# One-core vision-text network: four-head mixes in column quarters, full-row scores, and odd read products of the scan on GpSimd

**Trace summary.** The page is one execution under the profiler, slowest core; times in us unless marked ns, Lnnn a source line. Parts: engine busy times, 40 slices in busy tenths (PEclk is TensorE's granted clock), DMA queues, the critical chain, the costliest instruction groups (busy, mean ns, idle before and its releaser), DMA issues. The chain is left out here.

```text
span 1005.6 us, 14138 instructions
## 1 busy us (share of the span) xinstructions
PE 660.7 (66%) x4088; PEld 449.8 (45%) x4089; DVE 657.7 (65%) x1303; ACT 357.9 (36%) x703; POOL 256.4 (25%) x255
## 2 busy tenths in 40 slices
PE   5915544566687660599991468888850059999990
PEld 5811112222343340376670337777750036666660
DVE  6851316989898779677774755464479955555554
ACT  2110436544451353332222323334362533333332
POOL 3126005545451102144430400000010103333310
PEclk9955556999999575699996668999955569999996
DMA  9000005000000541011114746000090301111105
GB/s 331 8 10 7 0 0 236 0 0 0 1 0 1 219 149 21 17 60 56 55 40 92 159 109 180 14 12 9 1 334 9 155 11 42 43 37 38 41 20 128
DMA packets 44375, 66.53 MB, mean 66 GB/s; under 512 B 19892, under 2 KB 37028, under 8 KB 42148
## 3 DMA queue, kind: packets, MB, share of 16 engines
q1 hardware_dynamic: 36676, 48.40, 15.7%
q0 software_dynamic: 5376, 12.85, 4.3%
q10 hardware_dynamic: 2272, 4.63, 1.5%
HBM read 54.37 MB, written 11.21 MB: 65 GB/s over the span
## 5 line engine op out<-in xcount | busy, mean ns | idle before, releaser
L1432 POOL DMA_INDIRECT y_rows<-e_y,slot_row x56 | 55.3, 988 | 175.9 <-DVE e_y L1547 175.9
L672 POOL TENSOR_TENSOR gated_input<-gate,input_gain 128x656 f32<-128x656 f32 x48 | 75.5, 1572 | 91.0 <-ACT gate L656 84.3
L1517 ACT ACTIVATE e_mh<-e_mt 128x384 f16<-128x384 f32 x112 | 49.0, 488 | 120.2 <-PE e_mt L1488 120.2
L1467 PE MATMUL e_y_ps<-wt,e_mh 128*128 x336 | 86.9, 326 | 3.0 <-DVE e_ml L1578 1.5
L2106 DVE TENSOR_REDUCE at_peak<-at_banks 82x2 f32<-82x456 f32 x96 | 55.8, 624 | 45.0 <-PE at_banks L1877 44.5
L1468 PE MATMUL e_y_ps<-wt,e_ml 128*128 x336 | 82.4, 246 | 0.0
L1915 PE MATMUL at_banks<-at_e,at_v 114*128 114x164 f32 x384 | 80.8, 318 | 1.2 <-ACT at_e L2056 1.2
L695 DVE TENSOR_TENSOR_SCAN state<-decay,driven_ps 128x656 f32<-128x656 f32 x48 | 73.0, 1520 | 6.1 <-DVE driven_ps L685 2.8
L1561 DVE SCALAR_TENSOR_TENSOR e_m<-e_up,e_sg 128x384 f32<-128x384 f32 x56 | 31.2, 558 | 62.1 <-ACT e_sg L1512 62.1
L660 ACT ACTIVATE decay<-ln_delta,a_tanh_bias 128x656 f32<-128x656 f32 x48 | 40.3, 840 | 76.6 <-DVE state L695 76.6
L750 PE MATMUL y_ps<-read_state,ident 128*128 128x328 f32 x192 | 64.1, 458 | 1.4 <-DVE read_state L701 1.4
(11 more groups left out here) (352 smaller groups left out, 1694.1 us busy)
## 6 DMA issues: line engine op xcount, KB each, us to landing
spare<-in_packed SPq DMA_DIRECT2D x4, 1728.0 KB, 8.8
wt<-in_packed SPq DMA_DIRECT2D x4, 1728.0 KB, 13.1
spare<-in_packed SPq DMA_DIRECT2D x4, 1152.0 KB, 9.5
wt<-in_packed SPq DMA_DIRECT2D x4, 1152.0 KB, 11.8
patchT<-in_patches SPq DMA_DIRECT2D x6, 720.0 KB, 9.9
spare<-y_rows SPq DMA_DIRECT2D x16, 240.0 KB
b_up<-in_L_ffn_b SPq DMA_DIRECT2D x1, 3072.0 KB, 11.4
tok_w_raw<-in_L_tok_w ACTq DMA_DIRECT2D x6, 480.0 KB, 9.2
```

Source lines behind the costliest of these rows:

```text
L672: nc.gpsimd.tensor_tensor(W[:, j], R[:, j % 2], G[:, unit_cols(u)], ALU.mult).then_inc(gated, 1)
L1467: nc.tensor.matmul(y_ps[:, 0:2 * D], mh[:, s, c * P:(c + 1) * P], w, start=c == 0, stop=False)
```

**Timings so far.**

| | before |
|---|---|
| median of three runs | 1007.1 us |
| profiled execution, its own time | 1007.35 us |
| span of its trace | 1005.6 us |
| PE busy | 660.7 us, 66% |
| PE weight loads | 449.8 us, 45% |
| VectorE busy | 657.7 us, 65% |
| ScalarE busy | 357.9 us, 36% |
| GpSimd busy | 256.4 us, 25% |
| first and last scan start (line 695) | 161.8 and 320.7 us |
| first and last exponential start (line 2056) | 603.5 and 725.1 us |

**Task.**

```python
# state scan (16 states, 192 channels)
A_bar = (1 + half) / (1 - half)              # half = 0.5 * delta * A
Bx = sqrt(delta) * B_sel / (1 - half) * 0.5 * (x + x_prev)
all_h = associative_scan(a * h + b over time, (A_bar, Bx))
y = sum_n(C_sel * all_h) + D_param * x

# attention (12 heads of 16, 64 bank keys beside 164 own keys)
qkv = x @ qkv_w.T + qkv_b
k_full = concat([k, bank_k]); v_full = concat([v, bank_v])
scores = q @ k_full.T / sqrt(16)
out = softmax(scores) @ v_full
h = h + out
```

**Modification.** In the scan ScalarE copies C of every odd step out of PSUM into `c_kept`, and GpSimd multiplies the odd states by it; VectorE keeps the even read products. PE waits for that copy instead of the read product before it spreads C again, and adds an odd read state two steps later. The first unit is unrolled, and the other two have their first four states ahead of the loop.

In attention a score covers both halves of one head instead of one half of two heads, the maxima are double buffered and found 13 pairs of heads ahead of the mixes, and the values have 32 columns to a head, so that four heads' mixes write four quarters of the partitions of one bank. Key slots are four instead of three and are cleared by GpSimd instead of being filled by DMA; the loads of the next experts' weights are issued inside the loop over batches instead of ahead of it. The output is turned and finished a half at a time. Scan:

```diff
+                    if j % 2 == 0 and not is_start(u, k):
+                        keep_c(i - 3, twin(u, k, j) - 2, u == 0 and k == 1 and j == 0)
+                def keep_c(i, h, first):
+                    act.wait_ge(c_ready, i + 1)
+                    if not first:
+                        act.wait_ge(read_odd, h)
+                    nc.scalar.activation(two(CS[:]), pc[:, :, 0:PIECE], ACT.Copy).then_inc(c_kept, 1)
...
+                    if j % 2 == 0 and not is_start(u, k):
+                        read_twin(i - 3, twin(u, k, j) - 2, u == 0 and k == 1 and j == 0)
+                def read_twin(i, h, first):
+                    pool.wait_ge(state, i + 1)
+                    pool.wait_ge(c_kept, h + 1)
+                    if not first:
+                        pool.wait_ge(summed_odd, h)
+                    nc.gpsimd.tensor_tensor(CH[:, 1], H[:, 1], CS[:], ALU.mult).then_inc(read_odd, 1)
...
-                    dve.wait_ge(c_ready, i + 1)
-                    if not is_start(u, k) or j >= 2:
-                        dve.wait_ge(summed, i - 1)
-                    nc.vector.tensor_tensor(two(CH[:, s]), two(H[:, s]), pc[:, :, 0:PIECE],
-                                            ALU.mult).then_inc(read, 1)
+                    if s == 0:
+                        dve.wait_ge(c_ready, i + 1)
+                        if not is_start(u, k) or j >= 2:
+                            dve.wait_ge(summed, twin(u, k, j))
+                        nc.vector.tensor_tensor(two(CH[:, 0]), two(H[:, 0]), pc[:, :, 0:PIECE],
+                                                ALU.mult).then_inc(read, 1)
...
-                    pe.wait_ge(read, i + 1)
+                    pe.wait_ge(c_kept if s else read, twin(u, k, j) + 1)
```

Attention:

```diff
-        v = [sb(f"v{s}", [KT, 2 * VW + P]) for s in range(2)]
+        v = [sb(f"v{s}", [KT, 2, HEADS, VCOLS]) for s in range(2)]
...
-            sp.dma_start(kz[0][:, :, 0:SEQ], key_fill).then_inc(keys_filled, 16)
-            for par in range(2):
-                rows = slice(64 * par + 3 * HD, 64 * par + 4 * HD)
-                zeros = key_fill[0:HD].rearrange("p n t -> p (n t)").unsqueeze(1)
-                sp.dma_start(q[rows].rearrange("p m t -> p (m t)").rearrange("p (a c) -> p a c", a=4),
-                             zeros.broadcast_to([HD, 4, HEADS * SEQ])).then_inc(q_zeroed, 16)
+            for s in range(SLOTS_K):
+                sp.dma_start(kz[s][SHIFT:SHIFT + 4].rearrange("p a n k -> p (a n k)"), ones_rows).then_inc(ones_k_in, 16)
...
-                half, pair = divmod(g, PAIRS)
-                c = slice(b * SEQ + half * HALF, b * SEQ + (half + 1) * HALF)
-                for j in range(2):
-                    last = nc.tensor.matmul(score_ps[0:HALF, g % 2, j * KEYS:(j + 1) * KEYS], q[:, pair, c],
-                                            kz[b % 3][:, 2 * pair + j, :], start=True, stop=True)
+                pair, par = divmod(n, 2)
+                for half in range(2):
+                    c = slice(b * SEQ + half * HALF, b * SEQ + (half + 1) * HALF)
+                    last = nc.tensor.matmul(score_ps[0:HALF, par, half * KEYS:(half + 1) * KEYS], q[0:ROWS, pair, c],
+                                            kz[s][0:ROWS, par, pair, :], start=True, stop=True)
...
-                last = nc.tensor.matmul(out, v[s][:, c], e[:, i % RING, w], start=first and t == 0,
-                                        stop=end and t == 1)
+                for r in range(4):
+                    last = nc.tensor.matmul(oT[VCOLS * r:VCOLS * (r + 1), g * SEQ:(g + 1) * SEQ],
+                                            v[b % 2][:, t, 4 * g + r, :],
+                                            e[:, (4 * k + r) % SLOTS_E, t * SEQ:(t + 1) * SEQ],
+                                            start=t == 0, stop=t == 1)
...
+            for i in range(2 * LEAD):
+                score(i)
+                if i == HEADS + 1:
+                    turn_peaks(0)
+                if i == HEADS + 3:
+                    make_v(0, 0)
+                    make_v(0, 1)
+                if HEADS + 4 <= i < HEADS + 7:
+                    project(2, (i - HEADS - 4,))
+                if HEADS + 7 <= i < HEADS + 10:
+                    project(3, (i - HEADS - 7,))
             score_turned(0)
             score_turned(1)
...
+            for j in range(PAIRS * BATCH):
+                b, p = divmod(j, PAIRS)
+                more = j + LEAD < PAIRS * BATCH
+                if p == 0 and b + 1 < BATCH:
+                    turn_peaks(b + 1)
+                if j + 2 < PAIRS * BATCH:
+                    score_turned(j + 2)
+                if more:
+                    score(2 * (j + LEAD))
...
+                if p % 2:
+                    mix(j // 2, 0)
+                if more:
+                    score(2 * (j + LEAD) + 1)
```

More of the change, by code:

```diff
@@ L623, in all_steps @@
             def all_steps(eng, step):
[L626 to L630, removed]
+                for k in range(STATES // 4):
+                    for j in range(4):
+                        step(0, k, j)
+                for u in range(1, UNITS):
+                    for j in range(4):
+                        step(u, 0, j)
+                    with eng.Fori(1, STATES // 4 - 1) as k:
                         for j in range(4):
@@ L637, in number, with twin @@
                 return u * STATES + 4 * k + j
+            def twin(u, k, j):
+                return u * STATES // 2 + 2 * k + j // 2
             def is_start(u, k):
-                return u == 0 and isinstance(k, int) and k == 0
+                return u == 0 and k == 0
             def unit_cols(u):
@@ L748, in step @@
                         spread(pb, u + 1, j - 2, b_ready)
[L749 to L752, removed]
+                    if s == 0:
+                        add_read(0, False)
+                    elif not (isinstance(k, int) and k == 0 and j == 1):
+                        add_odd(twin(u, k, j), False)
+                        if final and j == 3:
+                            add_odd(twin(u, k, j) + 1, True)
                     if final and j == 3 and u < UNITS - 1:
@@ L755, in step, with add_read, add_odd @@
                         open_sum()
+                def add_read(s, last_of_unit):
+                    for g in range(2):
+                        last = nc.tensor.matmul(py[:, g, 0:PIECE], ident[:], CH[:, s, g * PIECE:(g + 1) * PIECE],
+                                                start=False, stop=last_of_unit)
+                    last.then_inc(summed_odd if s else summed, 1)
+                def add_odd(h, last_of_unit):
+                    pe.wait_ge(read_odd, h)
+                    add_read(1, last_of_unit)
                 def open_sum():
@@ L1612, in attention @@
     QKM = 3
-    RING = 3
+    SLOTS_K = 4
+    SLOTS_E = 8
+    LEAD = 2 * PAIRS + 1
+    ROWS = 6 * HD
+    SHIFT = ROWS
     with ExitStack() as ctx:
@@ L1694, in attention @@
         banks = ctx.enter_context(nc.psum_tensor("at_banks", [P, 8, 512], F32))
-        st = [banks[:, s, :] for s in range(RING)]
-        oT = [banks[:, 3 + s, :] for s in range(2)]
+        st = [banks[:, s, :] for s in range(4)]
+        oT = banks[:, 4, :]
         fin = banks[:, 5, :]
         score_ps = banks[:, 6:8, :]
-        v_ps = banks[:, 7, :]
         block = ctx.enter_context(nc.Block())
[L1701 to L1709, removed]
         def tokens(b):
@@ L1740, in spread_k @@
[L1740 to L1748, removed]
+                for i in places:
+                    for par in range(2):
+                        at = 3 * HD * par + HD * i
+                        src = spread[(0, 1, 0)[i], 0:D, c].rearrange("(m a j) t -> j a m t", a=2, j=HD)
+                        sp.dma_start(q[at:at + HD, :, c], src[:, par]).then_inc(q_in[g], 16)
@@ new lines, in spread_k @@
+            def spread_k(b, places):
+                s = b % SLOTS_K
+                if b < SLOTS_K:
+                    sp.wait_ge(cleared_k, b + 1)
+                for i in places:
+                    for par in range(2):
+                        at = 3 * HD * par + HD * i
+                        src = spread[(0, 0, 1)[i], D:2 * D, tokens(b)].rearrange("(m a j) t -> j a m t", a=2, j=HD)
+                        sp.dma_start(kz[s][at:at + HD, par, :, 0:SEQ], src[:, par]).then_inc(k_in[s], 16)
@@ L1783, in _ @@
-            spread_k(2)
-            shift_to_q(0)
[L1785 to L1788, removed]
+            store_hi(0)
+            store_lo(0)
+            sp.wait_ge(stored_hi[0], 16)
+            spread_q(0, (0, 2))
+            spread_k(0, (0, 1))
+            sp.wait_ge(stored_lo[0], 16)
+            spread_q(0, (1,))
+            spread_k(0, (2,))
+            store_hi(1)
+            spread_k(1, (0, 1, 2))
@@ new lines, in _ @@
+            store_lo(1)
+            sp.wait_ge(stored_hi[1], 16)
+            sp.wait_ge(stored_lo[1], 16)
+            spread_q(1, (0, 1, 2))
+            spread_k(2, (0, 1, 2))
+            shift_to_q(0)
```

(229 more changed lines are left out.)

286 lines of the change are left out of this document (122 added, 164 removed).

**Predicted.** VectorE was taken to bound the scan and PE attention; 1007 us minus 15 us (scan) minus 27 us (attention: 20 loop, 7 prologue) gave 965 us, 8 in 10 between 942 and 988.

**After the run.** The kernel now needs 3.4% less time.

| | before | after |
|---|---|---|
| median of the runs | 1007.47 us (4 runs, 1006.93 to 1008.11) | 972.41 us (4 runs, 970.31 to 977.52) |
| ratio after / before | | 0.9659, 95% interval 0.9619 to 0.9700 |
| span of the profiled execution | 1005.6 us | 968.5 us |
| first to last scan start | 161.8 to 320.7: 158.9 us | 160.4 to 315.1: 154.7 us |
| attention's first instruction to its last addition | 553.4 to 728.9: 175.5 us | 549.8 to 692.2: 142.4 us |

Of the 37.1 us by which the spans differ, 33.1 us lie in attention, and 3.6 us had been gained when attention starts. The forecast was 27 us from attention and 15 us from the scan.

What follows compares the result with a forecast made beforehand.

Steps and rivals of the forecast that it cites:

- half of the mix cost goes: Attention's loop: 32-column weights and four heads in four quarters remove half the mix cost, 35 us; 20 us counted from the loop.
- the prologue is 7 us shorter: Attention before its loop: zero fills by DMA and two projections leave the path, 7 us less.
- 24 read products leave VectorE: Scan: every second read product goes to GpSimd, 24 times 0.84 is 20 us, minus 5 us for waits: 15 us less.
- The way to the other side: Scan and attention: GpSimd's product stretches, narrow mixes serialize, long lead delays the first exponential: 1015 us; slower given 0.06.

**Why the forecast was near: one term too large, one too small.**

- **The total.** Forecast 965 us with 942 to 988; measured 972.4 us. The sum was near by luck, as two errors of opposite sign met: the scan gave 2.6 instead of 15 us and attention 33.1 instead of 27 us in the profiled executions.
- **The main cause of the measured gain: four heads' mixes run side by side in four quarters of PE's columns.** A steady batch of attention's loop took 16.0 us before and 12.0 us after; over eight batches that makes some 32 of the 35.1 us measured. With everything changed except that three of four heads were sent to one quarter, a batch took 14.6 us and the kernel 991.1 us (one run); eight mix records then took 0.96 us instead of 0.42. So the running side by side is worth at least 2.6 of the 4.0 us of a batch, and 18.7 us of the kernel's time. Making the weights 128 columns wide again as well added only 0.3 us a batch (14.9 us; the kernel 996.9 us, one run). The remaining 1.1 us belong to the rest of attention's change, such as the new order of the scores and their lead; no run takes these apart.
- **The forecast's step that half of the mix cost goes, 35 us in eight batches, and that the loop gains 20 us by it.** The mechanism and the 35 us held, but the loop gained more than 20 us, mostly through a part of the change that the forecast had put at nothing there. From the start of one group to the next on PE, the 48 mix records of a batch took some 7.2 us of 16.0 before (0.60 us for four), not the forecast 9 of 15, and 2.5 us after (0.42 us for eight), an estimate of 37 us in eight batches. The loop shortened by 34.1 us from first to last exponential (121.6 to 87.5). Of this the narrow mixes, against wide ones in the same loop, are worth 2.9 us a batch or 23 us in eight, near the forecast 20; the other 1.1 us a batch, 9 us in eight, come from the rest of attention's change. VectorE's reduces did not become the limit: PE's matmuls did not wait for them in the new loop. PE was busy 20.9 of 25 us, and its longest wait was for ScalarE's exponential, 9.0 us of 67.
- **The forecast's step that the prologue is 7 us shorter.** Wrong. The first score did come 8.1 us earlier after attention's start, but the first exponential came at 50.3 us instead of 50.1. The shifts of batch 0 are issued to their DMA from 587.6 us and land 2.1 to 2.6 us later, yet the first transposed scores start at 599.55: PE has first to make the scores of 26 heads instead of 12 and the last two projections, and it ends by waiting for the low part of the last projection:

```profile
597.62 0.87 PE L1941 MATMUL at_banks<-at_kz,at_q 96*82 96x228 f16 x4 [0.24 <-DVE at_peak L2187]
599.55 0.75 PE L1969 MATMUL at_banks<-at_q,at_kz 100*114 100x164 f16 x8 [1.06 <-DVE at_qk_lo L2169]
```

- **The forecast's step that 24 read products leave VectorE, so that the scan is 15 us shorter after 5 us for waits.** Wrong by size, and the reason was missed. The work left VectorE as counted (24 products of 0.84 us) and GpSimd's product cost 1.57 us as counted, but the trace shortened by only 4.1 us from first to last scan and 2.6 us with the end of the last unit, and the scan's part of the change alone left the kernel at 1005.9 us against 1006.4 (10 and 13 runs). One buffer for the odd product tied VectorE, PE and GpSimd into a loop of 5.89 us a pair where VectorE's work is 5.56, and the later last product made two unit ends 2.5 us longer and the third 1.6 us. With two buffers in turn the kernel took 964.2 us instead of 972.4, and the scan with its last end was 13.0 us shorter than before the change, close to the forecast 15. The forecast had checked each engine's sum of work, but not the chain of buffers between them.
- **The way to the other side,** that GpSimd's product would stretch beside VectorE, did not occur: 1572 ns in the changed kernel, as its gated product before, and the scan stayed at 1520 ns. The mixes did not run one after another either (0.42 us a group, where one quarter for three heads took 0.96), and the longer lead cost the prologue's gain but did not delay the first exponential (50.3 us against 50.1). The Trainium skill ("SBUF — State Buffer", SBUF: two separate sides) says that when a VectorE operation with two SBUF inputs meets a GpSimd one that reads SBUF, the one that starts first keeps the other waiting for its whole length; the VectorE operations inside a unit each have one operand in PSUM, and the unchanged durations agree.
- **Left open:** which of attention's other edits has the remaining 1.1 us of a batch, and whether the scan's part alone gained anything: its trace shows 2.0 us less from the first scan to the end of the last unit, and the medians differ by 0.5 us, with an interval that holds both nothing and 2.0 us.

**What to carry to other kernels.**

Where several small products share the same kind of input and each fills only part of PE's columns, give each its own quarter of the output partitions and issue them one after another: the busy time of the group falls although no single record gets shorter, so look at the time to the next group and not at the mean. When work is moved to an idle engine, add up each engine's work, but also follow every buffer from its writer to the one that frees it; a buffer with one copy that passes through three engines in order can cost the gain, and a second copy gives it back. Follow it to the stage's last operation too: here the ends of the three units took back 6.5 of the 9.1 us that their steps had gained. Work that runs ahead to feed a loop is paid for before the loop's first step.

**What the runs showed that I had not expected.**

The same attention code took different times in two executions in which PE was granted a different clock, at the start of its loop and again at its end. The changed kernel, and then the same with two buffers for GpSimd's odd read product (PE, PEld, DVE, ACT, POOL; clock, DMA share, GB/s):

```profile
600.00:611.00 11.00, 10.56 (x83) 6.75 (x81) 5.67 (x10) 4.28 (x12) 0.00 (x0) 0.59 0.51 124
611.00:623.00 12.00, 9.99 (x110) 6.11 (x109) 9.02 (x21) 5.54 (x16) 0.00 (x0) 0.95 0.18 33
...
673.00:686.00 13.00, 9.68 (x137) 6.57 (x137) 2.68 (x9) 8.83 (x26) 0.00 (x0) 1.00 0.01 2
```

```profile
589.00:600.00 11.00, 10.95 (x80) 7.35 (x79) 5.78 (x11) 4.40 (x12) 0.00 (x0) 0.50 0.50 124
600.00:612.00 12.00, 10.84 (x74) 6.45 (x74) 5.43 (x12) 4.39 (x13) 0.00 (x0) 0.50 0.08 16
...
662.00:675.00 13.00, 10.81 (x113) 7.09 (x111) 6.52 (x18) 6.06 (x17) 0.00 (x0) 0.80 0.01 2
```

The second stayed at 0.50, the lower level of 1.2 GHz, for the loop's first 23 us although PE was busy for 21.8 of them. Its first to last exponential took 94.7 us instead of 87.5: 4.4 us of the difference lie ahead of the fourth batch's shift and 2.9 us behind the last one, where the clock had fallen again; between these both took 47.2 us. Comparing steady batches leaves this out; comparing the spans of single executions does not.

Narrow mixes also leave the weight loader idle for 4.0 us in 67 ahead of their groups with no wait shown ("issue", 22 times), about 0.18 us each, where the same kernel with weights of 128 columns shows 0.0 idle. The Trainium skill ("TensorEngine Tiling (Array Packing)", Key Properties) says that changing the tiling mode drains TensorE; the idle time agrees with it, and it is small beside the 0.54 us that each group gains by running side by side.
